# A transformer block with 4-bit weights on eight cores: another dealing of contraction rows, small f32 scale tiles, eight output tiles, and one streamed chunk in four

## The chip, the cores and the metric

The kernel runs as one program on the 8 cores of one Trainium2 chip. Every core computes 1024 of the 8192 tokens, reads all weights itself, and exchanges nothing with the others. The metric is the device time of the slowest core in microseconds (us). A core has TensorE (PE in the rows; PEld are its weight loads), VectorE (DVE), ScalarE (ACT), GpSimd (POOL) and SyncE (SP), with 16 DMA engines that serve the transfers issued from SP, ACT and POOL.

## The reference, cut to what matters

```python
def _dequant(q, s):                          # 128 consecutive rows share a row of scales
    scale_full = jnp.repeat(s, q.shape[0] // s.shape[0], axis=0)
    return (q.astype(s.dtype) - 8.0) * scale_full

def _L0_ffn_ref(x, gate_q, gate_s, up_q, up_s, down_q, down_s):
    Wg = _dequant(gate_q, gate_s)            # gate_q, up_q [4096, 11008], scales [32, 11008]
    Wu = _dequant(up_q, up_s)
    Wd = _dequant(down_q, down_s)            # down_q [11008, 4096], scales [86, 4096]
    g, u = x @ Wg, x @ Wu
    return (silu(g) * u) @ Wd

xn = _layernorm(x)                           # x [8192, 4096] f32
x = x + _L0_attn_ref(xn, Wq, Wk, Wv, Wo) + _L0_ffn_ref(xn, ...)
```

The attention has 32 query heads over one key and value head, a rotation of queries and keys, sigmoid scores in windows of 512 tokens at a stride of 256, and the projection by `Wo`.

## The kernel before

The work runs in four stages, one after the other. (1) Layer norm, transposes into `xnt`, queries, keys, values and attention into `at`. (2) The `Wo` stage: for each of 8 column blocks `hs` of 512 output columns, 32 contraction chunks are summed for 8 token blocks `tc` in the 8 PSUM banks, then x is added and the sum stored to the DRAM scratch `xa`. (3) Gate and up: for each of 86 hidden chunks `ic` of 128 rows, 128 matmuls, SiLU on ScalarE, and a product on VectorE that gives Y. (4) Down: as the second stage, with 86 contraction chunks for each `hs`; `xa` is added, and the result stored to `y`.

**Weights.** All weights come as *halves* of 128x2048 elements (`halves`, `w_load`) through a ring `wr` of eight buffers on POOL's queue, converted to 16 bits by the transfer. A half is loaded once the half eight places ahead of it has been used (`w_release`). Halves of gate, up and down weights are made into bf16 in place by one VectorE instruction each (`dequant`, L317): `(w - 8) * scale`. In the down stage the dequantization stands four halves ahead of its use in the program. A half of the down weights is four contraction chunks, so 32 matmuls; the last half of a pass has two chunks.

**Scales.** Before stage 3 the scales are rewritten as bf16 to DRAM (`gss`, `uss`, `dss`). In a chunk all 128 partitions have the same scale group, so that `s_load` copies 2048 scales to all 128 partitions for each half, from SP's queue into a ring `sr` of four tiles. A tile is loaded again when the dequantization that read it is done.

**Y.** Y has 86 chunks of 128x1024 bf16. Chunks 0 to 31 stay on chip (`ya`). The others are written to the DRAM scratch `ysp` from SP's queue. Once gate and up have let go of `xnt`, chunks 32 to 63 are loaded to its place (`yb`, four transfers of 2 MB on SP's queue), and chunks 64 to 85 are streamed anew in each down pass (`yc_load`: pairs of chunks, five buffers, ACT's queue). `ORD` is the order of the chunks in a pass: `ya`, the 22 streamed ones, `yb`.

**Output tiles.** `xo_load` loads a 128x512 f32 tile of x or `xa`, `xo_evac` adds the PSUM bank to it in place on VectorE (L718) and stores it. There are five such tiles for the eight token blocks of a pass, all moved on ACT's queue, so that a tile's next load follows its store in the program.

PE executes in the order of the program. A pass's matmuls (L741, `pass_half`) go half by half, token block by token block; the first half of a pass waits for each bank's evacuation.

Of the kernel before, what the change touches and what calls it, by code (L numbers as in the profile page):

```python
# [10 lines left out]
F32 = mybir.dt.float32  # L11
BF16 = mybir.dt.bfloat16
# [23 lines left out]

NYA = 32
NYB = 32
NYC = NIC - NYA - NYB
ORD = (list(range(NYA)) + list(range(NYA + NYB, NIC))  # L40
       + list(range(NYA, NYA + NYB)))

# [58 lines left out]
def build_nc():  # L101
# [37 lines left out]
    def sb(name, shape, dt, off):  # L139
# [55 lines left out]
    NS = 4  # L195
    sr = [sb(f"sr{i}", [128, 2048], BF16, f + 4096 * i) for i in range(NS)]
    f += 4096 * NS
    NXO = 5
# [9 lines left out]
    f = A_F  # L208
    NYR = 5
    yc = [sb(f"yc{i}", [128, 2 * TOWN], BF16, f + 4096 * i)  # L210
          for i in range(NYR)]
    f += 4096 * NYR
    assert f <= 229344

    st = contextlib.ExitStack()
    with st:
# [15 lines left out]
        s_s = [sem(f"s_s{i}") for i in range(NS)]  # L232
        s_sc = sem("s_sc")
# [24 lines left out]
        for src in (t_wk, t_wv):  # L258
            halves += [(src[:, c:c + 2048], 2048, None) for c in (0, 2048)]
        for h in range(NH):  # L260
            halves += [(t_wq[h][:, c:c + 2048], 2048, None)
                       for c in (0, 2048)]
        H_Q = 4
        H_O = len(halves)
        for hs in range(NHS):
            halves += [(t_wo[hs][:, c:c + 2048], 2048, None)
                       for c in range(0, NJ * 512, 2048)]
        H_G = len(halves)
        for ic in range(NIC):
            for src, ss in ((t_gq, t_gss), (t_uq, t_uss)):  # L270
                halves += [(src[ic][:, c:c + 2048], 2048,
                            ss[ic * D + c:ic * D + c + 2048])
                           for c in (0, 2048)]
        H_D = len(halves)
        for hs in range(NHS):
            for i0 in range(0, NIC, 4):
                n = 512 * min(4, NIC - i0)
                halves.append((t_dq[hs][:, i0 * 512:i0 * 512 + n], n,
                               t_dss[hs * 44032 + i0 * 512:
                                     hs * 44032 + i0 * 512 + n]))  # L280
        NHALF = len(halves)

        w_landed = {}
        w_ready = {}
        s_landed = {}
        q_done = {}

        def w_load(i, waits=()):
            src, n, sc = halves[i]
            sl = i % 8  # L290
            dst = wr[sl][:, 0:n]
            if sc is not None:
                dst = dst.bitcast(I16)
# [8 lines left out]
        def s_load(k, waits):  # L302
            if H_G + k >= NHALF:
                return
            src, n, sc = halves[H_G + k]
            s_landed[k] = dma("sync", sr[k % NS][:, 0:n],
                              sc.partition_broadcast(128), waits,
                              s_s[k % NS])

        def dequant(i):  # L310
            if i < H_G or i >= NHALF or i in w_ready:
                return
            k = i - H_G
            n = halves[i][1]
            w = wr[i % 8]
            w_ready[i] = dve(
                lambda v: v.scalar_tensor_tensor(  # L317
                    w[:, 0:n], w[:, 0:n].bitcast(I16), -8.0,
                    sr[k % NS][:, 0:n], ALU.add, ALU.mult),
                [w_landed[i], s_landed[k]])  # L320
            s_load(k + NS, [w_ready[i]])
# [382 lines left out]
        xo_i = 0  # L704
# [3 lines left out]
        def xo_load(src, hs, tc, extra=()):  # L708
            nonlocal xo_i
            sl = xo_i % NXO  # L710
            xo_i += 1
            xo_landed[(hs, tc)] = (sl, dma(
                "scalar", xo[sl][:, :], src[tc][:, hs * 512:(hs + 1) * 512],
                xo_tok[sl] + list(extra), s_xo[sl]))

        def xo_evac(dst, hs, tc):
            sl, landed = xo_landed[(hs, tc)]
            t = dve(lambda v: v.tensor_tensor(xo[sl][:, :], bank(tc),  # L718
                                              xo[sl][:, :], ALU.add),
                    [landed, pass_tok[(hs, tc)]])  # L720
            bank_free[tc] = [t]
            xo_tok[sl] = [dma("scalar", dst[tc][:, hs * 512:(hs + 1) * 512],
                              xo[sl][:, :], [t], s_xo[sl])]
# [4 lines left out]
        dma("gpsimd", t_gss.rearrange("(p c) -> p c", p=128), t_gs, [], s_sc)  # L728
        dma("gpsimd", t_uss.rearrange("(p c) -> p c", p=128), t_us, [], s_sc)
        sc_done = dma("gpsimd", t_dss.rearrange("(p c) -> p c", p=128), t_ds,  # L730
                      [], s_sc)
# [21 lines left out]
        evs = [(hs, tc) for hs in range(NHS) for tc in range(NTC)]  # L753
        for n in range(NXO):
            xo_load(t_xs[2:10], *evs[n])
        for k in range(NS):
            s_load(k, attn_done + [at_ready[NH - 1], sc_done])
        ev_n = 0
        for hs in range(NHS):
            for q in range(8):  # L760
                i = H_O + hs * 8 + q
                for d2 in range(4, 6):
                    dequant(i + d2)
                lw = [at_ready[min(4 * q + 3, NH - 1)]] if hs == 0 else []
                t_o = pass_half(
                    hs, i, list(range(4 * q, 4 * q + 4)), NJ,
                    lambda k, tc: at[:, k * TOWN + tc * 128:
                                     k * TOWN + tc * 128 + 128], lw)
            for tc in range(NTC):
                xo_evac(t_xa, hs, tc)  # L770
# [93 lines left out]
        yc_landed = {}  # L864
        yc_free = {n: [gu_read, (s_act, s_act.v)]
                   + [ysp_stored[x] for x in range(NIC - NYT, NIC)]
                   for n in range(NYR)}
        NPC = NYC // 2
        yc_n = 0

        def yc_load():
            nonlocal yc_n
            n = yc_n
            if n >= NHS * NPC:
                return
            yc_n += 1
            sl, a = n % NYR, NYB + 2 * (n % NPC)
            stored = [ysp_stored[NYA + a], ysp_stored[NYA + a + 1]]
            yc_landed[n] = dma(
                "scalar", yc[sl][:, :].rearrange("p (a t) -> p a t", t=TOWN),  # L880
                t_ysp[a:a + 2].rearrange("a p t -> p a t"),
                yc_free[sl] + stored, s_yc[sl])

        for n in range(NYR):
            yc_load()
        xo_i = 0
        for n in range(NXO):
            xo_load(t_xa, *evs[n], extra=xa_stored)
        ev_n = 0
        NPH = (NIC + 3) // 4  # L890
        for hs in range(NHS):
            def lhs(k, tc, hs=hs):
                if k < NYA:
                    src, c = ya, k * TOWN
                elif k < NYA + NYC:
                    n = hs * NPC + (k - NYA) // 2
                    src, c = yc[n % NYR], ((k - NYA) % 2) * TOWN
                else:
                    src, c = yb, (k - NYA - NYC) * TOWN
                return src[:, c + tc * 128:c + tc * 128 + 128]  # L900

            for q in range(NPH):
# [5 lines left out]
                for k in ks:  # L908
                    if k < NYA:
                        if hs == 0 and k >= NYA - 4:  # L910
                            lw.append(y_tok[(k, 1)])
                    elif k < NYA + NYC:
                        n = hs * NPC + (k - NYA) // 2
                        lw.append(yc_landed[n])
                        if (k - NYA) % 2 == 1:
                            used.append(n)
                    elif hs == 0:
                        lw.append(yb_landed[(k - NYA - NYC) // 8])
# [6 lines left out]
            for tc in range(NTC):  # L925
                xo_evac(t_y, hs, tc)
                ev_n += 1
                if ev_n + NXO - 1 < len(evs):
                    xo_load(t_xa, *evs[ev_n + NXO - 1])
# [107 lines left out]
```

How the kernel before makes its waits and increments, by code:

```python
        def replay(obj, recs):  # L82
            for need, emit, sem, n in recs:
                for h, v in need:
                    obj.wait_ge(h, v)
                ins = emit(obj)
                if sem is not None:
                    ins.then_inc(sem.h, n)
```

## Time and profile before

| what | value |
|---|---|
| median of 3 runs | 5245.3 us (5238.62 to 5252.07) |
| profiled execution | 5245.7 us, its span 5244.2 us (core 3, the slowest) |
| spans of the 8 cores | 5209.9 to 5244.2 us |
| PE busy | 4831.4 us, 92% |
| DVE, ACT, POOL busy | 38%, 8%, 7% |
| moved by DMA | 778.01 MB, of it SP's queue (q1) 318.28, POOL's (q0) 341.89, ACT's (q10) 114.10 |
| stages on PE | attention until 948.8 us, `Wo` until 1472.4, gate and up until 3848.2, down until the end |

PE's busy time is the sum of its matmuls as the profile models their ends. Matmuls overlap, so a stage is better read by its length and its count of matmuls. A megabyte of DMA is counted by what arrives: a half of 128x2048 in 16 bits is 0.524 MB.

### The profile page before, as it was taken

The numbers are of one execution on the slowest core, as the hardware profiler recorded it, in microseconds if no ns is written. First come the engines' busy times: TensorE is split into PE (matmuls) and PEld (weight loads), VectorE is DVE, ScalarE is ACT, GpSimd is POOL, SyncE is SP. The second block draws the span as 40 slices with busy tenths as digits, with TensorE's granted clock in tenths as the row PEclk, the third lists the DMA queues.
The fourth block names the chain that finished last, engine by engine and source line by source line (L and its number), as shares of the span: only waits on it lengthen the run. The fifth ranks groups of instructions, "written<-read, shape, count | busy, mean of one in ns | idle before, by whom it ended". The sixth has DMA issues, their size and how long they took to land.

```text
span 5244.2 us, 58519 instructions; the slowest of 8 cores (5209.9 to 5244.2 us)
## 1 busy us (share of the span) xinstructions
PE 4831.4 (92%) x23564; PEld 2244.7 (43%) x23564; DVE 1995.0 (38%) x2925; ACT 398.1 (8%) x391; POOL 345.9 (7%) x659
## 2 busy tenths in 40 slices
PE   2699998788899999999999999999978989898888
PEld 1455554333344444444444444444433434343333
DVE  3478887100133333333333333333313333333332
ACT  2333333000000000000000000000000000000000
POOL 0000000000000000000000000000000000000000
PEclk9799998899999999999999999999988999999999
DMA  5343333466687777778877887787788988898874
GB/s 159 88 66 51 54 51 57 102 127 128 126 178 150 150 156 157 149 149 164 164 158 161 167 163 156 163 167 163 155 210 188 209 189 184 191 196 207 179 186 118
DMA packets 244651, 778.01 MB, mean 148 GB/s; under 512 B 25920, under 2 KB 26176, under 8 KB 242752
## 3 DMA queue, kind: packets, MB, share of 16 engines
q0 software_dynamic: 94032, 341.89, 40.6%
q1 hardware_dynamic: 88544, 318.28, 23.2%
q10 hardware_dynamic: 61808, 114.10, 7.0%
q8 instruction: 189, 3.10, 0.2%
q14 instruction: 78, 0.64, 0.0%
HBM read 1068.32 MB, written 49.82 MB: 213 GB/s over the span
## 4 chain that ended last, share of the span: by engine, by line
PE 85%; DMA 8%; DVE 3%; issue 1%; ACT 1%; SPq 1%; ACTq 0%; DVEq 0%
PE ps L803 45%; PE ps L741 27%; PE ps L487 7%; DMA y<-xo 2%; PE ps L614 2%; DMA yc<-ysp 2%; DMA xa<-xo 2%; PE ps L585 2%; DVE bst L350 1%; SPq L251 1%; ACT xnb L364 1%; DMA vm<-vmask 1%; DMA sr<-dss 1%; PE ps L383 1%; DMA xo<-xs 1%
## 5 line engine op out<-in xcount | busy, mean ns | idle before, releaser
L803 PE MATMUL ps<-xnt,wr 128*128 128x512 bf16 x11008 | 2376.1, 379 | 0.0
L803 PEld LDWEIGHTS ps<-xnt,wr 128*128 128x128 bf16 x11008 | 1077.1, 98 | 1298.8
L317 DVE SCALAR_TENSOR_TENSOR wr<-wr,sr 128x2048 bf16<-128x2048 int16 (+1 forms) x520 | 1160.6, 2270 | 773.3 <-DMA wr<-dqt 652.7
L741 PE MATMUL ps<-wr,ya 128*128 128x512 bf16 x2048 | 473.7, 394 | 70.4 <-DVE xo L718 70.4
L741 PE MATMUL ps<-wr,at 128*128 128x512 bf16 x2048 | 468.6, 392 | 55.2 <-DVE xo L718 55.2
L487 PE MATMUL ps<-xnt,wr 128*128 128x512 bf16 x2048 | 463.6, 380 | 0.0
L741 PE MATMUL ps<-wr,yb 128*128 128x512 bf16 x2048 | 452.5, 379 | 0.0
L839 DVE TENSOR_TENSOR yt<-sg,ps 128x512 bf16<-128x512 f32 x108 | 74.2, 687 | 926.9 <-PE ps L803 926.9
L741 PE MATMUL ps<-wr,yc 128*128 128x512 bf16 x1408 | 333.3, 393 | 73.1 <-DMA yc<-ysp 44.2
L718 DVE TENSOR_TENSOR xo<-ps,xo 128x512 f32<-128x512 f32 x128 | 85.5, 688 | 710.6 <-PE ps L741 462.0
L741 PEld LDWEIGHTS ps<-wr,ya 128*128 128x128 bf16 x2048 | 204.0, 100 | 338.7 <-issue 113.9
L741 PEld LDWEIGHTS ps<-wr,at 128*128 128x128 bf16 x2048 | 203.7, 100 | 319.7 <-issue 94.8
L741 PEld LDWEIGHTS ps<-wr,yb 128*128 128x128 bf16 x2048 | 200.4, 98 | 241.7
L487 PEld LDWEIGHTS ps<-xnt,wr 128*128 128x128 bf16 x2048 | 200.8, 98 | 229.3 <-issue 2.0
L824 ACT ACTIVATE sg<-ps 128x512 f32<-128x512 f32 x172 | 102.6, 597 | 2231.9 <-PE ps L803 2231.9
L741 PEld LDWEIGHTS ps<-wr,yc 128*128 128x128 bf16 x1408 | 140.8, 101 | 255.3 <-issue 102.5
L839 DVE TENSOR_TENSOR ya<-sg,ps 128x512 bf16<-128x512 f32 x64 | 43.9, 687 | 525.9 <-PE ps L803 525.9
L598 ACT ACTIVATE pt<-ps 128x1536 bf16<-128x1536 f32 x128 | 185.6, 1450 | 351.0 <-PE ps L585 351.0
L251 POOL DMA_DIRECT2D wr<-dqt x176 | 92.9, 528 | 1291.5 <-PE ps L741 1220.7
L383 PE MATMUL ps<-ident_sb,xnb 128*128 128x128 bf16 x384 | 39.9, 295 | 139.5 <-ACT xnb L364 139.4
L251 POOL DMA_DIRECT2D wr<-gqt x172 | 90.8, 528 | 1110.2 <-PE ps L803 1063.2
L614 PE MATMUL ps<-vaug,pt 128*128 128x130 bf16 x1536 | 117.1, 228 | 50.4 <-DVE ac L656 39.5
(58 smaller groups left out, 1345.7 us busy)
## 6 DMA issues: line engine op xcount, KB each, us to landing
sr<-gss SPq DMA_DIRECT2D x172, 512.0 KB, 6.4
sr<-uss SPq DMA_DIRECT2D x172, 512.0 KB, 7.2
wr<-gqt POOLq DMA_DIRECT2D x172, 512.0 KB, 9.1
wr<-uqt POOLq DMA_DIRECT2D x172, 512.0 KB, 6.3
sr<-dss SPq DMA_DIRECT2D x168, 512.0 KB, 8.1
wr<-dqt POOLq DMA_DIRECT2D x168, 512.0 KB, 9.1
yc<-ysp ACTq DMA_DIRECT2D x88, 512.0 KB, 11.5
wr<-wqt POOLq DMA_DIRECT2D x64, 512.0 KB, 6.8
```

The lines of the kernel that those rows point to most:

```text
L251: return P.op(eng, lambda e: e.dma_start(out, in_), waits, sm, 16)
L317: lambda v: v.scalar_tensor_tensor(w[:, 0:n], w[:, 0:n].bitcast(I16), -8.0, sr[k % NS][:, 0:n], ALU.add, ALU.mult),
L383: ins = t.transpose(bankbf(b)[:, k * 128:(k + 1) * 128], xnb[p2][:, j * 128:(j + 1) * 128], ident[:, :])
L487: ins = t.matmul(bank(ts)[:, :], wr[i % 8][:, k * 128:(k + 1) * 128], xnt[:, j * TOWN + ts * 512:j * TOWN + ts * 512 + 512], start=(j == 0 ...
L585: ins = t.matmul(ps[:, 1024 + col + d0:1024 + col + d0 + m], krt[:, kc * 128:(kc + 1) * 128], qr[h % 3][:, q0 + d0:q0 + d0 + m], start=Tru ...
L598: t = act(lambda s: s.activation(pt[h % 2][:, g * 1536:(g + 1) * 1536], ps[:, 1024:2560], AF.Sigmoid, bias=0.0, scale=SCALE), [t] + pt_fre ...
L614: ins = t.matmul(ps[:, (5 + qi) * 512 + part * VW: (5 + qi) * 512 + part * VW + VW], pt[h % 2][:, off + qc * 128 - q0: off + qc * 128 - q0 ...
L718: t = dve(lambda v: v.tensor_tensor(xo[sl][:, :], bank(tc), xo[sl][:, :], ALU.add), [landed, pass_tok[(hs, tc)]])
L741: ins = t.matmul(bank(tc), lhs(k, tc), wr[i % 8][:, n * 512:(n + 1) * 512], start=(k == 0), stop=(k == nk - 1))
L803: ins = t.matmul(bank(b), wr[i % 8][:, k * 128:(k + 1) * 128], xnt[:, j * TOWN + ts * 512: j * TOWN + ts * 512 + 512], start=(j == 0), sto ...
L824: t = act(lambda s, ts=ts, par=par: s.activation(sg[par][:, ts * 512:(ts + 1) * 512], bank(4 * par + ts), AF.Silu, bias=0.0, scale=1.0), w ...
L839: v.tensor_tensor(dst[:, c + ts * 512:c + ts * 512 + 512], sg[par][:, ts * 512:(ts + 1) * 512], bank(b), ALU.mult),
```

## The change

The host deals the contraction rows otherwise. Partition p of the model features now holds rows 32p to 32p+31 (`FEAT`), so that each partition has a single scale group through all 32 chunks; the hidden rows are dealt likewise (`_hidden_rows`), with three stretches of the down order (`SEG`: chunks 0 to 41, 42 to 83, 84 and 85) in each of which a partition stays in one group. The scale of a gate or up half is then a 128x128 f32 tile that is the same for its 16 chunks, and that of a down half a 128x512 tile. `dequant` reads it with a step of zero over the chunks. A transfer of 128x1024 f32 (`su`, two buffers) serves four `ic`, and three tiles `sdn` serve a down pass. The scratch scales and the broadcast loads are gone. There are eight output tiles: a pass's eight stores are followed by the eight loads of the next. The down order takes three kept chunks and one streamed one; streamed chunks are loaded singly into seven buffers, from SP's queue.

```diff
-ORD = (list(range(NYA)) + list(range(NYA + NYB, NIC))
-       + list(range(NYA, NYA + NYB)))
+_kept = iter(range(NYA + NYB))
+_streamed = iter(range(NYA + NYB, NIC))
+ORD = [next(_streamed) if n % 4 == 3 or n == NIC - 1 else next(_kept)
+       for n in range(NIC)]
+SEG = [0] * 42 + [1] * 42 + [2] * 2
...
-        def s_load(k, waits):
-            s_landed[k] = dma("sync", sr[k % NS][:, 0:n],
-                              sc.partition_broadcast(128), waits,
-                              s_s[k % NS])
+        def su_load(g, waits):
+            if g < NG:
+                su_landed[g] = dma("sync", su[g % 2][:, :], t_su[g], waits,
+                                   s_su[g % 2])
+        def sd_load(hs, seg, waits):
+            if hs < NHS:
+                sd_landed[(hs, seg)] = dma("sync", sdn[seg][:, :],
+                                           t_sdn[hs, seg], waits, s_sd[seg])
+        def dq_op(w, scale, waits):
+            n, c = w.shape[-1], scale.shape[-1]
+            w3 = w.rearrange("p (a c) -> p a c", c=c)
+            s3 = scale.unsqueeze(1).broadcast_to([128, n // c, c])
+            return dve(lambda v: v.scalar_tensor_tensor(
+                w3, w.bitcast(I16).rearrange("p (a c) -> p a c", c=c), -8.0,
+                s3, ALU.add, ALU.mult), waits)
...
-                lambda v: v.scalar_tensor_tensor(
-                    w[:, 0:n], w[:, 0:n].bitcast(I16), -8.0,
-                    sr[k % NS][:, 0:n], ALU.add, ALU.mult),
-                [w_landed[i], s_landed[k]])
-            s_load(k + NS, [w_ready[i]])
...
+        xo_load(t_xa, 0, xa_stored)
         for hs in range(NHS):
...
-            for tc in range(NTC):
-                xo_evac(t_y, hs, tc)
-                ev_n += 1
-                if ev_n + NXO - 1 < len(evs):
-                    xo_load(t_xa, *evs[ev_n + NXO - 1])
+            xo_evac(t_y, hs)
+            if hs + 1 < NHS:
+                xo_load(t_xa, hs + 1)
...
+        yc_free = {n: r2_free if n == 0 else
+                   [su_read] if n < 5 else [y_tok[(NIC - 2, 1)]]
+                   for n in range(NYR)}
...
+            yc_landed[n] = dma("sync", yc[sl][:, :], t_ysp[ic - NYA],
+                               yc_free[sl] + [ysp_stored[ic]], s_yc[sl])
```

The order on SP's queue where gate and up end and down begins, before: `ysp<-yt` stores the last chunk of Y, `yb` are the four kept blocks, `sr` the scales.

```order
L251 DMA ysp<-yt_115 128x1024
L251 DMA sr_106<-dss 128x2048 [waits s_dve]
L251 DMA sr_107<-dss 128x2048 [waits s_dve]
L251 DMA ysp<-yt_116 128x1024 [waits s_dve]
L251 DMA yb<-ysp 128x8x1024 [waits s_pe,s_yt2,s_yt0,s_yt1]
L251 DMA yb<-ysp 128x8x1024 [waits s_yt1,s_yt2,s_yt0]
L251 DMA yb<-ysp 128x8x1024 [waits s_yt0,s_yt1,s_yt2]
L251 DMA yb<-ysp 128x8x1024 [waits s_yt2,s_yt0,s_yt1]
L251 DMA sr_104<-dss 128x2048 [waits s_dve]
L251 DMA sr_105<-dss 128x2048 [waits s_dve]
```

The same place of the same queue with the change, where `yc` are the single streamed chunks.

```order
L274 DMA ysp<-yt_120 128x1024 [waits s_dve]
L274 DMA yc_122<-ysp 128x1024 [waits s_yt1]
L274 DMA yc_123<-ysp 128x1024 [waits s_yt2]
L274 DMA yc_124<-ysp 128x1024 [waits s_yt0]
L274 DMA yc_125<-ysp 128x1024 [waits s_yt1]
L274 DMA yc_126<-ysp 128x1024 [waits s_yt2]
L274 DMA yc_127<-ysp 128x1024 [waits s_yt0]
L274 DMA yc_128<-ysp 128x1024 [waits s_yt1]
L274 DMA yb<-ysp 128x8x1024 [waits s_pe]
L274 DMA yb<-ysp 128x8x1024 x3
L274 DMA yc_122<-ysp 128x1024 [waits s_pe,s_yt2]
L274 DMA yc_123<-ysp 128x1024 [waits s_pe,s_yt0]
```

Scale loads stood behind `yb` and are gone from there; seven streamed chunks now stand between the last store of Y and `yb`, and the eighth (the second `yc_122`) behind it.

PE's first matmuls of the down stage, before: `wr` is the weight half, `ya` the kept Y.

```order
L803 MATMUL ps<-xnt,wr_46 128x512 x16
L741 MATMUL ps<-wr_47,ya 128x512 [waits s_dve,s_act]
L741 MATMUL ps<-wr_47,ya 128x512 x3
L741 MATMUL ps<-wr_47,ya 128x512 [waits s_act]
L741 MATMUL ps<-wr_47,ya 128x512 x11
```

The same with the change.

```order
L844 MATMUL ps<-xnt,wr_46 128x512 x16
L784 MATMUL ps<-wr_47,ya 128x512 [waits s_dve,s_yc0,s_act]
L784 MATMUL ps<-wr_47,ya 128x512 x2
L784 MATMUL ps<-wr_47,yc_122 128x512
L784 MATMUL ps<-wr_47,ya 128x512 [waits s_act]
```

The first half of the down stage now waits for a streamed chunk (`s_yc0`), where it read only `ya`; each later half has one such chunk too.

ACT's queue at the end of a down pass, before: `y<-xo` is a store, `xo<-xa` the load of a tile for a later token block.

```order
L251 DMA y<-xo_108 128x512 [waits s_dve]
L251 DMA xo_108<-xa 128x512 [waits s_xo0]
L251 DMA y<-xo_109 128x512 [waits s_dve]
L251 DMA xo_109<-xa 128x512 [waits s_xo1]
L251 DMA y<-xo_110 128x512 [waits s_dve]
L251 DMA xo_110<-xa 128x512 [waits s_xo2]
```

The same with the change.

```order
L274 DMA y<-xo_112 128x512 [waits s_dve]
L274 DMA y<-xo_113 128x512 [waits s_dve]
L274 DMA y<-xo_114 128x512 [waits s_dve]
L274 DMA xo_107<-xa 128x512 [waits s_xo0]
L274 DMA xo_108<-xa 128x512 [waits s_xo1]
L274 DMA xo_109<-xa 128x512 [waits s_xo2]
```

Store and load of a tile alternated, and a pass's last three tiles were loaded within its own evacuation; now all eight loads follow the eight stores and belong to the next pass.

## Rows read from the trace of the kernel before

**Rows 1.** Stage windows: us, busy (count) PE, PEld, DVE, ACT, POOL; PEclk, DMA, GB/s.

```profile
948.80:1472.40 523.60, 468.40 (x2050) 203.65 (x2049) 53.63 (x66) 1.02 (x1) 33.28 (x63) 0.92 0.63 131
1472.40:3848.20 2375.80, 2375.80 (x11009) 1077.06 (x11008) 878.56 (x517) 103.86 (x173) 181.52 (x344) 1.00 0.79 159
3848.20:5244.20 1396.00, 1237.59 (x5505) 545.13 (x5503) 424.19 (x237) 0.00 (x0) 89.21 (x169) 0.93 0.82 188
```

**Rows 2.** Who waited for whom: us in total, times, longest.

```profile
PE ps L741 <- DVE xo L718: 125.6, 42, 7.2
...
DVE wr L317 <- DMA sr<-dss: 70.0, 1, 70.0
...
PE ps L741 <- DMA yc<-ysp: 44.2, 12, 8.8
...
PE ps L741 <- DVE wr L317: 28.9, 1, 28.9
```

**Rows 3.** PE's waits in the `Wo` stage alone (948 to 1473 us).

```profile
PE ps L741 <- DVE xo L718: 55.2, 21, 6.3
```

**Rows 4.** Timeline at a pass's end in `Wo`: start, length, what, [idle before].

```profile
1333.69 0.69 DVE L718 TENSOR_TENSOR xo<-ps,xo 128x512 f32<-128x512 f32 x1 [0.17 <-PE ps L741]
...
1349.69 0.69 DVE L718 TENSOR_TENSOR xo<-ps,xo 128x512 f32<-128x512 f32 x1 [6.48 <-DMA xo<-xs]
...
1350.53 1.87 PE L741 MATMUL ps<-wr,at 128*128 128x512 bf16 x4 [6.14 <-DVE xo L718]
```

**Rows 5.** Timeline of PE where `Wo` begins.

```profile
948.67 13.62 PE L741 MATMUL ps<-wr,at 128*128 128x512 bf16 x50
```

**Rows 6.** Timeline from gate and up to down.

```profile
3849.28 0.32 SPq L251 DMA_DIRECT2D ysp<-yt  x1
3850.10 46.42 SPq L251 DMA_DIRECT2D yb<-ysp  x4
...
3896.62 76.72 SPq L251 DMA_DIRECT2D sr<-dss  x15
...
3929.87 17.70 DVE L317 SCALAR_TENSOR_TENSOR wr<-wr,sr 128x2048 bf16<-128x2048 int16 x8 [69.99 <-DMA sr<-dss]
3932.52 16.32 PE L741 MATMUL ps<-wr,yc 128*128 128x512 bf16 x64 [28.86 <-DVE wr L317]
```

**Rows 7.** Queues in 3870 to 3896 us: packets, MB, share of 16 engines.

```profile
q0 software_dynamic: 544, 1.97, 45.7%
q1 hardware_dynamic: 1064, 2.14, 28.9%
q10 hardware_dynamic: 1064, 2.05, 24.9%
```

**Rows 8.** Issues from 3848.2 to 3929.8 us: count, KB each, median us to landing.

```profile
wr<-dqt POOLq DMA_DIRECT2D x9, 512.0 KB, 11.7
...
ysp<-yt SPq DMA_DIRECT2D x1, 256.0 KB, 8.3
```

**Rows 9.** DMA issues of the whole run, two of them.

```profile
xo<-xa ACTq DMA_DIRECT2D x64, 256.0 KB, 4.7
y<-xo ACTq DMA_DIRECT2D x64, 256.0 KB, 4.8
```

**Rows 10.** VectorE by line and form: count, busy us, mean ns, idle before.

```profile
L317 DVE SCALAR_TENSOR_TENSOR wr<-wr,sr 128x2048 bf16<-128x2048 int16 x512 | 1150.8, 2286 | 750.0 <-DMA wr<-dqt 629.5 <-DMA sr<-dss 70.0 <-DMA wr<-uqt 26.3
...
L419 DVE TENSOR_TENSOR qr<-rt,rt 128x256 bf16<-128x256 f32 x128 | 54.3, 424 | 13.3
...
L317 DVE SCALAR_TENSOR_TENSOR wr<-wr,sr 128x1024 bf16<-128x1024 int16 x8 | 9.8, 1225 | 23.2 <-DMA wr<-dqt 23.2
L419 DVE TENSOR_TENSOR krt<-rt,rt 128x512 bf16<-128x512 f32 x2 | 1.4, 692 | 0.2
```

**Rows 11.** Timeline at the end: the last matmuls, the evacuation.

```profile
5176.95 52.40 PE L741 MATMUL ps<-wr,yb 128*128 128x512 bf16 x242
...
5226.43 3.08 DVE L718 TENSOR_TENSOR xo<-ps,xo 128x512 f32<-128x512 f32 x5 [43.06 <-PE ps L741]
```

More of the change, by code:

```diff
@@ L39, with _hidden_rows @@
 NYC = NIC - NYA - NYB
-ORD = (list(range(NYA)) + list(range(NYA + NYB, NIC))
-       + list(range(NYA, NYA + NYB)))
+_kept = iter(range(NYA + NYB))
+_streamed = iter(range(NYA + NYB, NIC))
+ORD = [next(_streamed) if n % 4 == 3 or n == NIC - 1 else next(_kept)
+       for n in range(NIC)]
+FEAT = (32 * np.arange(128)[None, :] + np.arange(NJ)[:, None]).reshape(-1)
+SEG = [0] * 42 + [1] * 42 + [2] * 2
+def _hidden_rows():
+    rows = np.zeros((NIC, 128), np.int64)
+    group = np.zeros((3, 128), np.int64)
+    group[:, 0:86] = np.arange(86)
+    m = np.arange(42)
+    group[0, 86:], group[1, 86:] = 2 * m, 2 * m + 1
+    group[2, 86:] = np.where(m < 21, 84, 85)
+    for n, ic in enumerate(ORD):
+        rows[ic, 0:86] = 128 * np.arange(86) + n
+        if n < 84:
+            rows[ic, 86:] = 128 * group[SEG[n], 86:] + 86 + n % 42
+        else:
+            rows[ic, 86:] = 128 * group[2, 86:] + 86 + 2 * (m % 21) + n - 84
+    return rows, group
 QBLK = [(0, 1), (0, 2), (0, 3), (1, 4), (2, 4), (3, 4)]
@@ L194, in build_nc @@
     f = A_R2
[L195 to L198, printed above, removed]
+    sdn = [sb(f"sdn{i}", [128, 512], F32, f + 2048 * i) for i in range(3)]
+    f += 2048 * 3
+    NXO = 8
     xo = [sb(f"xo{i}", [128, 512], F32, f + 2048 * i) for i in range(NXO)]
@@ L201, in build_nc @@
     A_F = f
+    su = [sb(f"su{i}", [128, 1024], F32, f + 4096 * i) for i in range(2)]
+    f += 8192
     sg = [sb(f"sg{i}", [128, TOWN], F32, f + 4096 * i) for i in range(2)]
@@ L207, in build_nc @@
     assert f <= 229344
[L208 to L212, printed above, removed]
+    A_YC0 = f
+    f += 2048
     assert f <= 229344
+    NYR = 7
+    yc = [sb(f"yc{i}", [128, TOWN], BF16, A_YC0 if i == 0
+             else A_F + 2048 * (i - 1)) for i in range(NYR)]
     st = contextlib.ExitStack()
@@ L231, in build_nc @@
         s_w = [sem(f"s_w{i}") for i in range(8)]
-        s_s = [sem(f"s_s{i}") for i in range(NS)]
-        s_sc = sem("s_sc")
+        s_su = [sem(f"s_su{i}") for i in range(2)]
+        s_sd = [sem(f"s_sd{i}") for i in range(3)]
         s_xo = [sem(f"s_xo{i}") for i in range(NXO)]
@@ L258, in build_nc @@
         for src in (t_wk, t_wv):
-            halves += [(src[:, c:c + 2048], 2048, None) for c in (0, 2048)]
+            halves += [(src[:, c:c + 2048], 2048) for c in (0, 2048)]
         for h in range(NH):
-            halves += [(t_wq[h][:, c:c + 2048], 2048, None)
+            halves += [(t_wq[h][:, c:c + 2048], 2048)
                        for c in (0, 2048)]
@@ L269, in build_nc @@
         for ic in range(NIC):
-            for src, ss in ((t_gq, t_gss), (t_uq, t_uss)):
-                halves += [(src[ic][:, c:c + 2048], 2048,
-                            ss[ic * D + c:ic * D + c + 2048])
+            for src in (t_gq, t_uq):
+                halves += [(src[ic][:, c:c + 2048], 2048)
                            for c in (0, 2048)]
@@ L312, in dequant @@
                 return
-            k = i - H_G
             n = halves[i][1]
             w = wr[i % 8]
-            w_ready[i] = dve(
-                lambda v: v.scalar_tensor_tensor(
-                    w[:, 0:n], w[:, 0:n].bitcast(I16), -8.0,
-                    sr[k % NS][:, 0:n], ALU.add, ALU.mult),
-                [w_landed[i], s_landed[k]])
-            s_load(k + NS, [w_ready[i]])
+            if i < H_D:
+                ic, which = (i - H_G) // 4, (i - H_G) // 2 % 2
+                g, c = ic // 4, which * 512 + ic % 4 * 128
+                w_ready[i] = dq_op(w[:, 0:n], su[g % 2][:, c:c + 128],
+                                   [w_landed[i], su_landed[g]])
+                if (i - H_G) % 16 == 15:
+                    su_load(g + 2, [w_ready[i]])
+                return
+            hs, q = (i - H_D) // NPH, (i - H_D) % NPH
+            for seg in range(3):
+                ps_ = [p for p in range(4 * q, 4 * q + n // 512)
+                       if SEG[p] == seg]
+                if not ps_:
+                    continue
+                a, b = ps_[0] - 4 * q, ps_[-1] + 1 - 4 * q
+                w_ready[i] = dq_op(w[:, a * 512:b * 512], sdn[seg][:, :],
+                                   [w_landed[i], sd_landed[(hs, seg)]])
+                if ps_[-1] == NIC - 1 or SEG[ps_[-1] + 1] != seg:
+                    sd_load(hs + 1, seg, [w_ready[i]])
         XORD = [2, 3, 4, 5, 6, 7, 8, 9, 0, 1, 10, 11]
@@ L701, in build_nc, with xo_load, xo_evac @@
                      sg_tok[(NH - 1, 3)]]
-        xo_i = 0
         xo_tok = [attn_done + [] for _ in range(NXO)]
         xo_landed = {}
[L708 to L723, printed above, removed]
+        def xo_load(src, hs, extra=()):
+            for tc in range(NTC):
+                xo_landed[tc] = dma(
+                    "scalar", xo[tc][:, :],
+                    src[tc][:, hs * 512:(hs + 1) * 512],
+                    xo_tok[tc] + list(extra), s_xo[tc])
+        def xo_evac(dst, hs):
+            for tc in range(NTC):
+                t = dve(lambda v, tc=tc: v.tensor_tensor(
+                    xo[tc][:, :], bank(tc), xo[tc][:, :], ALU.add),
+                    [xo_landed[tc], pass_tok[(hs, tc)]])
+                bank_free[tc] = [t]
+                xo_tok[tc] = [dma("scalar",
+                                  dst[tc][:, hs * 512:(hs + 1) * 512],
+                                  xo[tc][:, :], [t], s_xo[tc])]
         pass_tok = {}
@@ L727, in build_nc @@
         at_all = [at_ready[NH - 1]]
[L728 to L731, printed above, removed]
         def pass_half(hs, i, ks, nk, lhs, lwaits):
@@ L751, in pass_half @@
             return t
[L753 to L758, printed above, removed]
+        r2_free = attn_done + [at_ready[NH - 1]]
+        xo_load(t_xs[2:10], 0, r2_free)
+        for g in range(2):
+            su_load(g, r2_free)
+        for seg in range(3):
+            sd_load(0, seg, r2_free)
         for hs in range(NHS):
@@ L852, in build_nc, with yc_load @@
                               s_yt[sl])
+        yc_landed = {}
+        su_read = w_ready[H_D - 1]
+        yc_free = {n: r2_free if n == 0 else
+                   [su_read] if n < 5 else [y_tok[(NIC - 2, 1)]]
+                   for n in range(NYR)}
+        yc_n = 0
+        def yc_load():
+            nonlocal yc_n
+            n = yc_n
+            if n >= NHS * NYC:
+                return
+            yc_n += 1
+            sl, ic = n % NYR, NYA + NYB + n % NYC
+            yc_landed[n] = dma("sync", yc[sl][:, :], t_ysp[ic - NYA],
+                               yc_free[sl] + [ysp_stored[ic]], s_yc[sl])
+        for n in range(NYR):
+            yc_load()
         yb_landed = []
@@ L863, in build_nc @@
                 waits, s_yb[q]))
[L864 to L890, printed above, removed]
+        xo_load(t_xa, 0, xa_stored)
         for hs in range(NHS):
             def lhs(k, tc, hs=hs):
[L893 to L897, printed above, removed]
-                else:
-                    src, c = yb, (k - NYA - NYC) * TOWN
+                ic = ORD[k]
+                if ic < NYA:
+                    src, c = ya, ic * TOWN
+                elif ic < NYA + NYB:
+                    src, c = yb, (ic - NYA) * TOWN
+                else:
+                    n = hs * NYC + ic - NYA - NYB
+                    src, c = yc[n % NYR], 0
                 return src[:, c + tc * 128:c + tc * 128 + 128]
@@ L908, in build_nc @@
                 for k in ks:
[L909 to L918, printed above, removed]
+                    ic = ORD[k]
+                    if ic >= NYA + NYB:
+                        used.append(hs * NYC + ic - NYA - NYB)
+                        lw.append(yc_landed[used[-1]])
+                    elif ic >= NYA and hs == 0:
+                        lw.append(yb_landed[(ic - NYA) // 8])
                 if hs == 0 and q == 0:
@@ L924, in build_nc @@
                     yc_load()
[L925 to L929 removed]
+            xo_evac(t_y, hs)
+            if hs + 1 < NHS:
+                xo_load(t_xa, hs + 1)
         P.op("sync", lambda sy: sy.nop(), [x for tk in xo_tok for x in tk])
@@ L976 @@
     down_s = np.asarray(L0_ffn_down_s, np.float32)
+    x, Wq, Wk, Wv = x[:, FEAT], Wq[:, FEAT], Wk[:, FEAT], Wv[:, FEAT]
+    Wo = Wo[FEAT]
+    rows, group = _hidden_rows()
+    hid = rows.reshape(-1)
+    gate_q, up_q = gate_q[FEAT][:, hid], up_q[FEAT][:, hid]
+    down_q = down_q[hid][:, FEAT]
+    sut = np.zeros((22, 128, 2, 4, 128), np.float32)
+    for which, s in enumerate((gate_s, up_s)):
+        s = np.repeat(s[:, hid], 4, axis=0).reshape(128, NIC, 128)
+        for ic in range(NIC):
+            sut[ic // 4, :, which, ic % 4] = s[:, ic]
+    sut = sut.reshape(22, 128, 1024)
+    sdt = np.ascontiguousarray(
+        down_s[:, FEAT][group].reshape(3, 128, NHS, 512).transpose(2, 0, 1, 3))
     wqt = np.ascontiguousarray(
```

45 lines of the change are left out of this document (16 added, 29 removed).

## The prediction

> **What bounds the kernel now.** I read the stages first. Gate and up, 11008 matmuls in 2375.80 us, are one unbroken stretch of PE at a granted clock of 1.00 (the 2.4 GHz level) [rows 1]: 0.2158 us a matmul, and no edit that leaves the matmuls alone can shorten it. Its DMA share of 0.79 costs it nothing. The other two stages run matmuls of the same size, so the same pace says what they lose. `Wo` has 2048 matmuls, 442.0 us, and takes 523.60: 81.6 lost. Down has 5504, 1187.8 us, and takes 1396.00 to the end: 208.2 lost [rows 1]. Together 289.8 us are open to a change; the attention before 948.8 us is left as it is.
>
> Next I looked at whom PE waits for. Three lines name it: the evacuation of the output tiles (L718), 125.6 us in 42 waits; streamed Y, 44.2 us in 12; and one wait of 28.9 us for a dequantization, which itself waited 70.0 us for a scale tile [rows 2]. Of the 125.6 us, 55.2 lie in `Wo` [rows 3] and so 70.4 in down. The timeline of one pass end shows the first line's mechanism: the fifth tile is evacuated at once, 0.17 us behind its neighbour, but the seventh only after 6.48 us of waiting for its own load, and PE stood 6.14 us for it. The four matmuls behind the wait took 1.87 us where 4 x 0.2158 = 0.86 is the pace [rows 4]: after a wait PE ran at about half speed, the 1.2 GHz level. That is a second price of each wait. In `Wo`, 81.6 - 55.2 - 2.8 (its first 50 matmuls took 13.62 us for 10.8 [rows 5]) leaves 23.6 us for seven pass ends, 3.4 us each. In down, 208.2 - 28.9 - 44.2 - 70.4 - 14.9 of tail (last matmul at 5176.95 + 52.40 = 5229.35, end of the span 5244.2 [rows 11]) leaves 49.8 us of the same kind.
>
> **Scales.** Removed are 520 broadcast loads, and with them the wait of 28.9 us. The rows show where it came from: SP issued `yb` at 3850.10, was held by these four transfers until 3896.5, and only then issued the next scales; VectorE had them at 3929.87 and PE restarted at 3932.52 [rows 6]. The new scale tiles stand ahead of `yb`: the three of the down stage are loaded in the `Wo` stage, and each is loaded anew (0.26 MB) twelve halves of 6.9 us or more ahead of its next use. What is late next in that place is priced under streaming.
>
> The dequantizations stay: 520, and 8 more, since the half with chunks 40 to 43 falls into two scale stretches. Two instructions of 1024 columns for one of 2048 are 2 x 1.225 - 2.286 = 0.16 us [rows 10], 1.3 us in all on an engine that is busy 878.56 of 2375.80 us [rows 1]: nothing on the path. Their scale operand becomes f32, with a step of zero over the chunks. No row has that form. The bf16 form costs (2286 - 1225) / 1024 = 1.04 ns a column; an addition of two f32 tiles in SBUF costs (692 - 424) / 256 = 1.05 [rows 10]. So I take 2.29 us again; a gain is bounded by the hidden time, nothing, and a loss costs nothing until an instruction nears the 6.9 us of its half (the rival below). The three transfers that made the bf16 scratch go from POOL's queue, where no PE wait names them: nothing, and in front of `Wo` nothing to win.
>
> **Output tiles.** All eight tiles of a pass are loaded during the pass before its end, 55 us or more ahead of need for a transfer that lands in 4.7 us [rows 9]. Evacuations then follow each other at 0.69 + 0.17 = 0.86 us [rows 4]. In `Wo` that is the pace at which PE finishes the banks, and the next pass wants bank k at 0.86k after its start. In down the last half has two chunks, 3.45 us: bank k is free at about 1.5 + 0.86k after that half begins, and wanted at 3.45 + 0.86k. So no wait stays: 125.6 us go, with the clock loss behind them. The dequantizations queued behind the eight evacuations have four halves in hand. Behind the last matmul remain evacuations to 5226.43 + 7 x 0.86 + 0.69 = 5233.1 and a store of 4.8 us [rows 9, 11], with its issue about 9.0 us after the last matmul instead of 14.9.
>
> **Streaming.** Before, 22 chunks were wanted in 22 x 8 x 0.2158 = 38 us: 5.77 MB, 152 GB/s. Now it is 0.262 MB in each half of 6.9 us, 38 GB/s, with seven chunks (48 us) in hand. In seven of the eight passes I see no wait, and 44.2 us go.
>
> The first pass is another matter, and here the change adds two waits. First, its first half now needs a streamed chunk, and that load stands on SP's queue behind the last store of Y, which is issued at 3849.28, 1.1 us after gate and up end [rows 6]. That store took 8.3 us to land [rows 8], a tile outside the crowd of that size 4.7 [rows 9]. A chunk behind it lands between 3854.4 and some 3865; I take 3858.2, so PE stands 10.0 us (6 to 17), and then loses 3.4. Behind it wait only PE's own matmuls. Second, the eighth chunk, wanted by the eighth half, is issued behind `yb`. With the store, the eight chunks and `yb` that is 0.262 x 9 + 8.39 = 10.75 MB on SP's queue. Between 3870 and 3896, with the DMA engines fully busy, SP's and ACT's queues moved 2.14 + 2.05 = 4.19 MB in 26 us, 161 GB/s, beside 1.97 MB of weights [rows 7]. ACT's queue has nothing there now: its `xo` loads no longer stand behind `yc`, and go out behind the last SiLU, 64 matmuls or 13.8 us earlier, 2.1 MB, 13 us at that rate. So I give SP all 161 GB/s: 66.8 us, and 6 more until the first bytes land, which the 8.3 us of the store show (its 0.262 MB would take 1.6). The chunk lands at 3922; the eighth half would begin at 3858.2 + 3.4 + 7 x 6.9 = 3909.9. PE stands 12 us and loses 3.4. Bounds: no wait at all, or, if SP's queue kept its own 82 GB/s, 131 us and a wait of 76.
>
> The trace has equal turns: SP's and ACT's queues moved 1064 packets each there [rows 7]. The Trainium skill says so as a rule (DMA: Bandwidth & Descriptors, Queues, rings and completion order): each DMA engine goes round the queues that have work, packet by packet, so that a silent queue's turns fall to the others. By it the wait is the 12 us that I take; a queue that kept its own share would make the sum 5060, the first rival.
>
> The rest of `yb` is wanted from the eleventh half on, 69 us after the start, and stands ahead of the eighth chunk. The weights landed in 11.7 us in the crowd [rows 8], with 27 us in hand.
>
> **The sum.** Lost before: 289.8. Kept or new: 2.8 (start of `Wo`) + 13.4 + 15.4 + 9.0 = 40.6. The gain is 249.2 us on the profiled 5245.7, which makes 4996.5; the profiled run lay 0.4 above the median, so 4996.
>
> **The rivals.** (1) SP's queue stays at 82 GB/s and the eighth half waits 76 us in place of 12: 5060. For it: that is what it moved. Against: ACT's queue moved as much beside it.
> (2) Streamed chunks stay late in every pass, now singly: the 44.2 us and 12 x 3.4 of clock come back, 5081. For it: 256 KB took 8.3 us in the crowd [rows 8]. Against: 48 us in hand, and a quarter of the rate.
> (3) The change doesn't do what it says for the output tiles, because eight stores and eight loads in a row on ACT's queue (4.2 MB) are late: 125.6 + 14 x 3.4 back, 5169. Against: at 161 GB/s that is 26 us of a pass of 55 or 148.
> (4) Slower: the f32 operand with a step of zero makes a dequantization so long that VectorE sets the pace of gate and up. Four of them and two products of 0.69 us fill the 27.6 us of an `ic` from 6.56 us on; 86 x (4t + 1.4 - 27.6) + 176 x (t - 6.9) eats the 249 us at t = 7.15 us, and at 7.3 the time is 5325. For it: no row has the form. Against: that is three times the row, and f32 tiles cost no more a column.
>
> **How the numbers follow.** The forecast has 0.66 (its own range 4970 to 5030, from hardly any wait in the first pass to some 56 us); (1) 0.14, (2) 0.07, (3) 0.05, (4) 0.04; 0.03 for gains that are paid back to within 0.3%, 16 us, about what a measurement of this kernel can tell from no change; 0.01 for other gains. Faster is 0.66 + 0.14 + 0.07 + 0.05 + 0.01 = 0.93, same 0.03, slower 0.04. The range is 4960 to 5065: the forecast with a little below its lower end, and (1); most of (2) and all of (3) and (4) lie outside.
>
> **What the profile will show.** Right: `Wo` in about 445 us and seven of the down passes in 148.5 each, at a granted clock of 1.00; no PE wait on an evacuation; a PE wait of some 10 us where down begins and one of some 12 in front of its eighth half, both on `yc`; dequantizations of 2.3 us; SP's queue at about 112 MB in place of 318, streamed Y and all. Wrong: a single wait of 50 us or more in the first pass (1), `yc` waits in later passes (2), waits on the evacuation (3), dequantizations over 5 us (4), or a clock below 1.00 in passes without waits.

## The result and the profile after

The changed kernel took 0.9504 of the time before, 95% interval 0.9475 to 0.9533. Two of its executions took 4984.5 and 4985.9 us against 5238.6 to 5252.1; the forecast was 4996, so 0.9525 of 5245.3. In four more executions, 5201.1 to 5903.2 us, the cores of one die had a clearly lower granted clock, and every time below is of executions, or of cores, without that. The profiled one has a span of 4984.3 us, 259.9 less than before.

The stages come first again, with the columns of [rows 1]:

```profile
949.20:1393.80 444.60, 444.60 (x2050) 201.04 (x2048) 55.04 (x68) 1.02 (x1) 33.25 (x63) 0.99 0.73 150
1393.80:3769.70 2375.90, 2375.90 (x11009) 1076.87 (x11006) 874.55 (x515) 103.97 (x173) 181.60 (x344) 1.00 0.51 88
3769.70:4984.30 1214.60, 1193.60 (x5505) 539.61 (x5504) 423.82 (x245) 0.00 (x0) 89.20 (x169) 0.99 0.68 148
```

Gate and up kept its 2375.9 us to a tenth, although its DMA share fell from 0.79 to 0.51: what was taken off the DMA engines there was worth nothing. `Wo` is 2.6 us over its 442.0 us of matmuls (81.6 before), down 26.8 over its 1187.8 (208.2 before), and the granted clock of both is 0.99, where it was 0.92 and 0.93.

Of PE's waits in the stages that changed, one line is left where [rows 2] has three:

```profile
PE ps L784 <- DMA yc<-ysp: 15.5, 2, 9.2
```

The timeline shows both of its waits. First, where gate and up end:

```profile
3770.60 0.32 SPq L274 DMA_DIRECT2D ysp<-yt  x1
3771.01 4.02 SPq L274 DMA_DIRECT2D yc<-ysp  x7
3775.12 27.78 SPq L274 DMA_DIRECT2D yb<-ysp  x4
...
3778.95 1.44 PE L784 MATMUL ps<-wr,ya 128*128 128x512 bf16 x3 [9.23 <-DMA yc<-ysp]
...
3784.00 0.81 PE L784 MATMUL ps<-wr,ya 128*128 128x512 bf16 x3
```

Then at the eighth half, whose chunk stood behind `yb` on SP's queue (it was issued at 3803.05 and landed 33.0 us later, 1.0 us behind the last transfer of `yb`):

```profile
3836.19 1.44 PE L784 MATMUL ps<-wr,ya 128*128 128x512 bf16 x3 [6.27 <-DMA yc<-ysp]
```

Three matmuls show 1.44 us where three at the pace show 0.81: after both waits PE ran at the 1.2 GHz level for some 5 us. (On the three cores where the second wait was 2.3 to 4.3 us, the three matmuls behind it show 0.81.) In place of [rows 4] the pass ends have evacuations 0.17 us behind each other, with none waiting for a load, and the matmuls of the next pass run through them:

```profile
1334.37 0.69 DVE L764 TENSOR_TENSOR xo<-ps,xo 128x512 f32<-128x512 f32 x1 [0.17 <-PE ps L784]
1334.74 10.52 PE L784 MATMUL ps<-wr,at 128*128 128x512 bf16 x48
1335.23 0.69 DVE L764 TENSOR_TENSOR xo<-ps,xo 128x512 f32<-128x512 f32 x1 [0.17 <-PE ps L784]
```

The dequantization with an f32 scale and a step of zero costs what it cost with a bf16 row of its own, 2286 ns in [rows 10]:

```profile
L341 DVE SCALAR_TENSOR_TENSOR wr<-wr,su 128x2048 bf16<-128x2048 int16 x344 | 765.9, 2286 | 42.3 <-DMA wr<-gqt 26.4 <-DMA wr<-uqt 15.9
L341 DVE SCALAR_TENSOR_TENSOR wr<-wr,sdn 128x2048 bf16<-128x2048 int16 x160 | 365.1, 2291 | 581.8 <-DMA wr<-dqt 581.8
```

And the queues while `yb` is loaded (3771 to 3836 us; columns as in [rows 7]): SP's queue moved 11.94 MB in 65 us, 184 GB/s, with ACT's silent.

```profile
q1 hardware_dynamic: 6103, 11.94, 62.4%
q0 software_dynamic: 1168, 4.26, 37.1%
```

### The profile page after: what moved, and what is told of

Its sections match the earlier page's. It is cut to its first block, busy times and chain, and to the rows that moved or that the text cites. A ratio compares the mean times of both kernels' runs of the same rounds, so it can differ in the third digit from the quotient of the medians.

```text
span 4984.3 us, 57491 instructions; the slowest of 8 cores (4971.5 to 4984.3 us)
## 1 busy us (share of the span) xinstructions
PE 4762.8 (96%) x23564; PEld 2236.2 (45%) x23564; DVE 1992.3 (40%) x2933; ACT 398.1 (8%) x391; POOL 344.5 (7%) x656
## 4 chain that ended last, share of the span: by engine, by line
PE 93%; DVE 3%; DMA 1%; issue 1%; ACT 1%; SPq 1%; DVEq 0%; ACTq 0%
PE ps L844 48%; PE ps L784 32%; PE ps L534 8%; PE ps L661 2%; PE ps L632 2%; DVE bst L397 1%; ACT xnb L411 1%; DMA vm<-vmask 1%; DMA yc<-ysp 1%; PE ps L430 1%; SPq L274 1%; PE ps L481 0%; DVE ct L691 0%; DVE ct L696 0%; DVE ac L703 0%
## 5 line engine op out<-in xcount | busy, mean ns | idle before, releaser
L341 DVE SCALAR_TENSOR_TENSOR wr<-wr,su 128x2048 bf16<-128x2048 int16 x344 | 765.9, 2286 | 42.3 <-DMA wr<-gqt 26.4
L341 DVE SCALAR_TENSOR_TENSOR wr<-wr,sdn 128x2048 bf16<-128x2048 int16 (+1 forms) x184 | 393.7, 2152 | 654.4 <-DMA wr<-dqt 654.4
L784 PE MATMUL ps<-wr,ya 128*128 128x512 bf16 x2048 | 561.4, 382 | 15.5 <-DMA yc<-ysp 15.5
L784 PE MATMUL ps<-wr,yb 128*128 128x512 bf16 x2048 | 567.5, 379 | 0.0
L784 PE MATMUL ps<-wr,yc 128*128 128x512 bf16 x1408 | 535.7, 380 | 0.0
L784 PE MATMUL ps<-wr,at 128*128 128x512 bf16 x2048 | 444.8, 381 | 0.0
L274 POOL DMA_DIRECT2D wr<-uqt x172 | 90.8, 528 | 1098.3 <-PE ps L844 1061.8
## 6 DMA issues: line engine op xcount, KB each, us to landing
xo<-xs ACTq DMA_DIRECT2D x64, 256.0 KB, 12.7
```

What stands on the lines that cost most here:

```text
L274: return P.op(eng, lambda e: e.dma_start(out, in_), waits, sm, 16)
L341: return dve(lambda v: v.scalar_tensor_tensor(w3, w.bitcast(I16).rearrange("p (a c) -> p a c", c=c), -8.0, s3, ALU.add, ALU.mult), waits)
L784: ins = t.matmul(bank(tc), lhs(k, tc), wr[i % 8][:, n * 512:(n + 1) * 512], start=(k == 0), stop=(k == nk - 1))
```

## The experiments

Theory: three separate causes were taken off PE, the late scales where down begins, the output tiles that were loaded within their own evacuation, and the streamed block; what is left stands on SP's queue at that one place. Rival: one common cause, the 270 MB of broadcast scale loads, made the transfers late, and with them gone the other edits matter little.

**Five output tiles.** The changed kernel, with `NXO` and the tile functions of before.

```diff
-    NXO = 8
+    NXO = 5
...
-            xo_evac(t_y, hs)
-            if hs + 1 < NHS:
-                xo_load(t_xa, hs + 1)
+            for tc in range(NTC):
+                xo_evac(t_y, hs, tc)
+                ev_n += 1
+                if ev_n + NXO - 1 < len(evs):
+                    xo_load(t_xa, *evs[ev_n + NXO - 1])
```

> The changed kernel with the output tiles of before: five of them, each loaded again right behind its store; scales and streaming stay changed. If the waits on the evacuation had their cause in the five tiles alone, all 125.6 us of them come back, with 3.4 us of slow clock at each of 14 pass ends: about 173 us over the changed kernel's 4985, so 5158. If instead the crowd of broadcast scale loads made the tile loads late, the waits come back only in part now that 268 MB are gone: 40 to 60% of it, 5060 to 5090, with the loads landing in about 3 us instead of 4.5.

Measured: 5178.6 and 5209.2 us, ratio to before 0.9854 (0.9661 to 1.0048); the profiled execution, the first, has a span 192.7 us over the changed kernel's. The waits came back whole, 125.6 us in 42 before:

```profile
PE ps L784 <- DVE xo L765: 125.2, 42, 6.0
...
PE ps L784 <- DMA yc<-ysp: 13.5, 2, 9.1
```

```profile
xo<-xs ACTq DMA_DIRECT2D x64, 256.0 KB, 4.4
...
xo<-xa ACTq DMA_DIRECT2D x64, 256.0 KB, 3.9
```

The loads landed in 4.4 and 3.9 us in place of 4.5 and 4.7, so the broadcast loads had next to no part in this. What the evacuation waits for is a store and the load behind it, one after the other, and that stayed as it was when the 270 MB had gone.

**The scales alone.** The kernel before, with the new dealing of rows, `su`, `sdn` and `dq_op`; five output tiles, the old `ORD`, and streamed Y in pairs on ACT's queue.

```diff
...
-                    sr[k % NS][:, 0:n], ALU.add, ALU.mult),
-                [w_landed[i], s_landed[k]])
-            s_load(k + NS, [w_ready[i]])
...
+                w_ready[i] = dq_op(w[:, 0:n], su[g % 2][:, c:c + 128],
+                                   [w_landed[i], su_landed[g]])
...
```

> The kernel before with the new dealing of rows and the small scale tiles alone; five output tiles, and streamed Y in pairs as a block on ACT's queue, as before. If each edit took away its own wait, only the 28.9 us wait for a dequantization where down begins goes, with 3.4 us of clock: about 5213, and the evacuation keeps about 125 us of PE's waits, streamed Y about 44. If the broadcast loads were the common cause (a DMA busy 0.82 of the down stage), the waits on streamed Y go too and those on the evacuation shrink: 5050 to 5120.

Measured: 5175.6 us in one execution, so without an interval; span 70.3 us under the one before. Neither account holds whole. The evacuation keeps its waits; those on streamed Y fall from 44.2 to 16.7 us, and of the 12 waits four remain:

```profile
PE ps L780 <- DVE xo L761: 120.7, 42, 6.4
...
PE ps L780 <- DMA yc<-ysp: 16.7, 4, 10.7
```

One of 10.7 us lies in the first pass, beside `yb`, and 6.0 us in the seven others together, where [rows 2] had most of the 44.2. A pair of streamed chunks lands in 6.9 us, and took 11.5 before:

```profile
yc<-ysp ACTq DMA_DIRECT2D x88, 512.0 KB, 6.9
```

So the streamed block was late for the rate that the scale loads took, and the theory's third cause was for the most part a result of the first. This kernel and the one with five output tiles differ in the streaming alone: 5175.6 against 5178.6 us in the profiled executions, four waits of 16.7 us against two of 13.5. The new streaming by itself shows no gain there. The streaming of before beside eight output tiles was not run.

**The streamed chunks in a block, seven and twelve buffers.** The changed kernel with the order of before; in the second also twelve buffers in the same space.

```diff
-ORD = [next(_streamed) if n % 4 == 3 or n == NIC - 1 else next(_kept)
-       for n in range(NIC)]
+ORD = (list(range(NYA)) + list(range(NYA + NYB, NIC))
+       + list(range(NYA, NYA + NYB)))
...
-    NYR = 7
+    NYR = 12
```

> The changed kernel with the order of before: 32 kept chunks, the 22 streamed ones in a block, 32 kept ones; still seven single buffers. If the seven buffers limit the block (a half uses four, so three are ahead, and the fourth can only be loaded when the half before has ended), each of about five halves of the block waits for one load of some 3 us and loses 1.5 of clock, in eight passes: 180 us more, less the 20 us of the two waits of the first pass, which go: about 5145. If what counted was the rate alone (152 GB/s in the block, which the relieved DMA engines can give), there are no waits and it is as fast as with more buffers: 4965.

> As the kernel with the streamed chunks in a block, but with twelve single buffers in the same space. If, with the broadcast loads gone, the DMA engines can give the block's 152 GB/s, no pass waits for streamed Y, and the two waits of the first pass (15.5 us and their clock) go as well, since the first streamed chunk is wanted 55 us after the stage's start: about 4965. If spreading the chunks over the pass was needed for the rate, waits of the order of before's 44 us and their clock come back: 5040 to 5070.

Measured: 5124.2 and 5129.4 us with seven (ratio 0.9727, 0.9580 to 0.9874), 4983.7 and 4984.1 with twelve (0.9456, 0.9314 to 0.9598). With seven buffers:

```profile
PE ps L781 <- DMA yc<-ysp: 119.0, 32, 15.0
```

One wait of 15.0 us in the first pass, and 31 of 3.4 us on average, about four in a pass: a load's time after the half before has ended, as the account by buffers has it (which had 40 waits, and so 20 us too much). With twelve no pass but the first waits, so the rate of 152 GB/s is there. But I had 4965 for it, and the time is the changed kernel's: there is one wait in the first pass that I had not seen, on the same queue. PE had let go of the thirteenth chunk's buffer at about 3831.0 us, 32 matmuls after 3824.14. SP was held by `yb` for 44.66 us and by a scale tile behind it for 15.39, so that it issued the chunk at 3839.85, and the chunk landed 20.1 us later, behind `yb`, whose last transfer landed at 3858.6 (core 1, granted clock 0.985):

```profile
3779.61 44.66 SPq L271 DMA_DIRECT2D yb<-ysp  x4
...
3824.14 20.88 PE L781 MATMUL ps<-wr,yc 128*128 128x512 bf16 x96
3824.36 15.39 SPq L271 DMA_DIRECT2D sdn<-sdt  x1
...
3839.85 18.31 SPq L271 DMA_DIRECT2D yc<-ysp  x12
...
3862.50 7.80 PE L781 MATMUL ps<-wr,yc 128*128 128x512 bf16 x23 [17.48 <-DMA yc<-ysp]
```

**The two waits that are left.** Three edits of the changed kernel, on where the streamed chunks are issued.

```diff
# yc_act: from the eighth chunk on, on ACT's queue
-            yc_landed[n] = dma("sync", yc[sl][:, :], t_ysp[ic - NYA],
+            eng = "sync" if n < NYR else "scalar"
+            yc_landed[n] = dma(eng, yc[sl][:, :], t_ysp[ic - NYA],
# yc_early: the first seven before the last store of Y
+                if ic == NIC - 1 and which == 0:
+                    for n in range(NYR):
+                        yc_free[n] = (r2_free if n == 0 else
+                                      [w_ready[H_D - 1]] if n < 5 else
+                                      [y_tok[(NIC - 2, 1)]])
+                        yc_load()
# both: the two together
```

> The changed kernel with streamed chunks from the eighth on issued from ACT's queue, the first seven still from SP's. If the eighth chunk is late only because it stands behind yb on SP's queue, its wait (6.3 us and 2.5 of clock) goes and the first one (9.2 us) stays: about 4976. If it is late because the DMA engines are full while yb is loaded, the wait stays within 2 us: 4985.

> The changed kernel with the first seven streamed chunks issued one ic earlier, ahead of the last store of Y, all from SP's queue. The first wait (9.2 us and 2.5 of clock) goes in either theory. If the eighth chunk lands at a time set by the queue in front of it (the last store and yb, now 1.8 MB less at 180 GB/s, some 10 us earlier), while PE reaches the eighth half 12 us earlier, that wait grows from 6.3 to about 8 us and the gain is about 10 us: 4975. If the eighth chunk has its own latency from the first half's end, its wait stays 6.3: 4973; and if nothing of it is lost, 4965.

> Both edits: the first seven streamed chunks ahead of the last store of Y, the later ones from ACT's queue. If the two waits of the first pass are all that is left of this kind, PE waits for no streamed chunk and the time is 15.5 us of waits and 5 of clock under the changed kernel: 4965. If a wait only moves on (to yb in the eleventh half, which now shares its turns with ACT's queue, or to the weights), a wait of 5 us or more shows on another line and the time stays at 4975 or more.

Measured: `yc_act` 4978.0 and 4979.7 us (ratio 0.9470, 0.9419 to 0.9521), `yc_early` 4985.5 in one execution, `both` 4968.0 to 4968.9 in three (0.9451, 0.9400 to 0.9501). The line of PE's waits, `yc_act` first:

```profile
PE ps L784 <- DMA yc<-ysp: 13.0, 1, 13.0
```

```profile
PE ps L784 <- DMA yc<-ysp: 17.2, 1, 17.2
```

On ACT's queue the eighth chunk is in time: it was late for its place in SP's queue. The wait that remains there, 13.0 us, is the first one: 8.4 to 13.0 on the eight cores, mean 10.1, where the changed kernel has 7.6 to 9.5, mean 8.6. `yc_early` took away the first wait and won nothing: one wait of 17.2 us at the eighth half stands for the two. PE went on at 3835.62, against 3836.19 in the changed kernel, though 1.8 MB less stood in front of that chunk. The queues say a part of what filled the time: in the same 65 us PE, which no longer paused at the start, drew more weights, 1260 packets of POOL's queue for 1168, and SP's queue got 56.0% of the engines in place of 62.4%. Over the eight cores, in 65 us from 1.3 us after the stage's start, SP's queue went from 61.0 to 55.3% and the weights from 38.3 to 41.4, so the weights took about half of what SP's queue lost; the other half is not explained.

```profile
3835.62 1.44 PE L784 MATMUL ps<-wr,ya 128*128 128x512 bf16 x3 [17.21 <-DMA yc<-ysp]
```

```profile
q1 hardware_dynamic: 5158, 10.22, 56.0%
q0 software_dynamic: 1260, 4.57, 43.0%
```

With both edits PE has no wait on streamed Y at all; from the first matmul of down to the end it is 1194.0 us, 6.2 over the pace, nearly all of it tail, and the clock is 1.00:

```profile
3772.45:4966.40 1193.95, 1188.11 (x5505) 538.48 (x5503) 423.81 (x245) 0.00 (x0) 89.22 (x169) 1.00 0.76 149
```

In 65 us from 3773.75, where nothing stops PE, the weights take 47.2% of the engines:

```profile
q0 software_dynamic: 1363, 4.97, 47.2%
```

This is the fastest version, some 17 us under the changed kernel.

**More on ACT's queue beside `yb`.**

```diff
-        xo_load(t_xa, 0, xa_stored)
+        xo_load(t_xa, 0, xa_stored + [gu_read])
```

> The changed kernel with the eight xo loads of the first down pass held back until the last product of gate and up, so that their 2.1 MB go from ACT's queue beside yb. If the DMA engines serve the queues in turns, SP's queue loses what ACT's gets, and the eighth chunk lands some 10 to 12 us later: its wait grows from 6.3 to 16 to 18 us, and the first wait by 1 to 4. If SP's queue has a share of its own, both waits stay within 2 us.

Measured: 4998.8 us in one execution, 13 more than the changed kernel. The waits:

```profile
PE ps L784 <- DMA yc<-ysp: 26.3, 2, 14.2
```

Over the eight cores the first wait grew from a mean of 8.6 us to 11.2 and the second from 3.3 to 14.5, by 11.2, where 2.1 MB at 184 GB/s are 11.4: SP's queue lost what ACT's got (12.3 MB went down to 10.0 on average, in 65 us from 1.3 us after the stage's start). The growth is as expected, the size is not: 12.2 to 15.7 for 16 to 18, since I had counted from the slowest core's 6.3.

## Why the prediction was right

- **What is open.** Pace and losses were read rightly: gate and up did not move, and the stages on either side of it came down to 2.6 and 26.8 us over the pace. No new limit showed behind the waits.
- **Output tiles.** The forecast gave them 125.6 us and 3.4 of clock at each pass end. Undone, they cost 192.7 us, 20 more than the 173 that this makes: 9.5 are the tail (last matmul of that kernel at 5162.0, its end at 5177.0, so 15.0 for 5.5), and most of the rest, some 0.8 at each of 14 pass ends, is clock.
- **Scales.** The wait of 28.9 us went, as forecast, and the dequantization kept its 2.29 us. The step gave too little to this edit: alone it is worth 70 us and takes 27.5 of the 44.2 us of `yc` waits as well.
- **Streaming.** That 44.2 us go in the later passes was right, the reason only half: the spreading was credited with it, but a block with twelve buffers has no wait there either. What spreading spares is buffers: seven serve, where the block with seven loses 139 us. The profiled spans give the three steps in a row: before 5244.2, with the new scales 5173.9, with the new streaming too 5177.0 (the kernel with five output tiles), with eight output tiles 4984.3. In this order the streaming, with the two waits that it adds, gains nothing.
- **The two new waits.** Both were forecast, at their places and with their causes. The first was put at 10.0 us and is 9.2. The second was put at 12 and is 6.3 (0 to 6.3 on the eight cores, mean 3.3): I gave SP's queue 161 GB/s, it had 184, because the weights, held up by PE's waits, took 37.1% of the engines and not 45.7 (in `both`, without a wait, they take 47.2). On the slowest core each cost 2.5 us of clock, 12 matmuls in 5.05 us, and not 3.4.
- **The tail.** 9.0 us were forecast; the last matmul ended at 4978.8, 5.5 before the end. The forecast took evacuations 0.86 apart, the pace at which PE finishes banks, but the five of [rows 11] that waited for no load took 3.08 us, so (3.08 - 0.69) / 4 = 0.60 apart; eight now take 4.88, and their last stores land in about 2.5 us where 4.8 was taken.

The mis-sized terms lie on one side: 40.6 us kept or new in the forecast, 29.4 measured, which is the 11 us by which 4996 is above 4985. Rival (1), a share of its own for SP's queue, would have shown a wait of 76 us, and the kernel with late `xo` loads contradicts its premise. Of (2) and (3) no wait is there. (4) falls with the 2286 ns.

The rule on turns that the forecast took from the Trainium skill (DMA: Bandwidth & Descriptors, Queues, rings and completion order) agrees with this: with ACT's queue silent SP's got more than both together had (184 GB/s for 161), and lost it again when 2.1 MB were put there.

## What to carry to other kernels

A stage that runs at the pace of its matmuls gives nothing back when DMA work is removed from it (share 0.79 to 0.51, the same 2375.9 us). The same traffic removed from a neighbouring stage can take a second wait along, so waits with different names should be traced to one rate before they are mended singly. A wait that is a round trip (store, then load, then use) went with three more buffers, eight for five, and not with bandwidth; six or seven were not run. And a wait taken away in front of a full queue can reappear whole behind it, as in `yc_early` (no gain): what has to leave is the place in the queue. `yc_act` won some 6 us, the two edits together 17.

## What the runs showed of the hardware that was not expected

- Eight tiles stored and then eight loaded in a row landed late each (`xo<-xs` 12.7 us and `xo<-xa` 16.3 against 4.5 and 4.7), without any wait on PE.
- In the last pass eight evacuations that found their banks ready took 4.88 us, 0.60 from one to the next ((4.88 - 0.69) / 7), where each shows 0.69 and those in step with PE are 0.86 apart. [rows 11] had the same 0.60.

```profile
4975.89 4.88 DVE L764 TENSOR_TENSOR xo<-ps,xo 128x512 f32<-128x512 f32 x8 [43.01 <-PE ps L784]
```

- SP, which issues `yb`, was held 27.8 us by these four transfers in the changed kernel and 27.5 to 46.4 in the other kernels; whatever is behind it in the program waits, even where its own buffers are free. In the changed kernel PE let go of the eighth chunk's buffer at about 3788.3 us, and SP issued its load at 3803.05.
